# Second-norm output in three buffers, two expert casts and the ws2 load moved to other places in the software DMA queue

### Which function is being tuned?

```python
def reference(x, ...):                       # x: (2, 8192, 1024) float32
    x = x + _layernorm(_L0_attn_ref(_layernorm(x), wq, wk, wv, wg, wo))
    x = x + _layernorm(_L0_ffn_ref(_layernorm(x), gate_w, gate_b, We1, be1, We2, be2, We3, be3,
                                   ws1, bs1, ws2, bs2, ws3, bs3))
    return x

# attention: q, k, v = x @ w.T in 16 heads of 64, rope on q and k, retention with a decay
#   per head (gamma) under a causal mask, no softmax; out * silu(x @ wg.T) @ wo.T
# ffn: a softmax gate chooses 2 of 16 experts (2 of 4 groups first) for each token
    h  = silu(xf @ We1[e] + be1) * (xf @ We3[e] + be3)        # 1024 -> 512
    y  = sum over the chosen experts of weight * (h @ We2[e] + be2)
    z  = silu(xf @ ws1 + bs1) * (xf @ ws3 + bs3) @ ws2 + bs2  # shared expert, 1024 -> 1024
    return y + z
```

### Which lines change?

`x2_bf` becomes one of three buffers, used in turn; the other two lie in the space of `combine_fm`, which is written in the shared stage. ScalarE waits for the transpose of the tile three before and for that tile's store, which has a semaphore per buffer; VectorE waits for those stores before it writes `combine_fm`. SyncE reloads an `xtile` slot one own tile later than before, after that tile's two stores are issued. Of the eight expert casts of the own stage six stay there (tiles 0, 2, 5, 7, 10 and 12), and two are issued behind the `ws1`/`ws3` pieces. The `ws2` load goes from there to behind the first four weight gathers, which is the start of the expert stage.

```diff
--- before.py
+++ after.py
@@ -29,6 +29,7 @@
 SBUF_END = 229376
 WNAMES = ("wq", "wk", "wv", "wg", "wo")
 XR = 6
+OWN_CASTS = (0, 2, 5, 7, 10, 12)
 YR = 6
 BIG = 1.0e30
 LANES = 4
@@ -171,6 +172,11 @@
     def at(tile):
         return nc.lookup_mloc(tile).addr
 
+    x2_alt = nc.alloc_sbuf_tensor_at("x2_alt", [128, 2, D], BF16, offset=at(combine_fm))
+
+    def x2_at(t):
+        return x2_alt[:, t % 3 - 1, :] if t % 3 else x2_bf[:, :]
+
     A.off = route_base
     GT = {n: A.alloc(f"gt_{n}", [128, NT, E], F32) for n in ("p", "s", "a", "b", "c", "d")}
     GS = {n: A.alloc(f"gs_{n}", [128, NT, 4], F32) for n in ("m1", "m2", "gs", "k", "w")}
@@ -305,7 +311,7 @@
         s_bn3, s_var3, s_nmr3, s_x2 = sem("ln3_bn"), sem("ln3_var"), sem("ln3_nmr"), sem("x2_tm")
         s_gl, s_gmx, s_gexp, s_comb = sem("gate_logits"), sem("gate_max"), sem("gate_exp"), sem("comb_ready")
         s_ct, s_cev = sem("comb_tr"), sem("combine_ready")
-        s_xc, s_x2d = sem("expert_cast"), sem("x2_stored")
+        s_xc, s_x2d = sem("expert_cast"), tuple(sem(f"x2_stored{i}") for i in range(3))
         s_ws13, s_ws2 = tuple(sem(f"ws13_{i}") for i in range(4)), sem("ws2")
         s_su1, s_su3, s_sus, s_suev = sem("su_h1"), sem("su_h3"), sem("su_silu"), sem("su_ready")
         s_cho, s_rank, s_inv = sem("chosen_ready"), sem("rank_mm"), sem("invert_mm")
@@ -361,11 +367,12 @@
             for t in range(NT):
                 b = (NPT + t) % XR
                 sp.wait_ge(s_x2, t + 1)
-                sp.dma_start(out=x2d_t[:, t, :], in_=x2_bf[:, :]).then_inc(s_x2d, 16)
+                sp.dma_start(out=x2d_t[:, t, :], in_=x2_at(t)).then_inc(s_x2d[t % 3], 16)
                 sp.dma_start(out=xscr_t[:, t, :], in_=xtile[:, b, :]).then_inc(s_spill[b], 16)
-                if t + XR < NT:
-                    sp.wait_ge(s_spill[b], 16 * (t // XR + 1))
-                    sp.dma_start(out=xtile[:, b, :], in_=x_own_t[:, t + XR, :]).then_inc(s_x[b], 16)
+                if 0 < t and t - 1 + XR < NT:
+                    c = (NPT + t - 1) % XR
+                    sp.wait_ge(s_spill[c], 16 * ((t - 1) // XR + 1))
+                    sp.dma_start(out=xtile[:, c, :], in_=x_own_t[:, t - 1 + XR, :]).then_inc(s_x[c], 16)
             for t in range(NT - XR, NT):
                 sp.wait_ge(s_spill[(NPT + t) % XR], 16 * (t // XR + 1))
 
@@ -464,14 +471,13 @@
                     if t > 2:
                         pool.wait_ge(s_x2, t - 2)
                     rsqrt(6 + (t - 1) % 2, s_nmr3)
-                if t < NT and t % 2 == 0:
-                    expert_cast(8 + t // 2)
+                if t in OWN_CASTS:
+                    expert_cast(8 + OWN_CASTS.index(t))
                 if t == NT - 1:
                     shared_piece(2)
                     shared_piece(3)
-                if t == NT:
-                    pool.wait_ge(s_ov, 2 * NT)
-                    pool.dma_start(out=ws2[:, :, :], in_=wshr[:, 16:24, :]).then_inc(s_ws2, 16)
+            for e in range(8 + len(OWN_CASTS), E):
+                expert_cast(e)
             off = bass.IndirectOffsetOnAxis
             last_row, last_y = pool.to_reg(E * 128 - 1), pool.to_reg(2 * TCORE - 1)
 
@@ -487,7 +493,8 @@
                                         in_offset=off(ap=tokx[:, k:k + 1], axis=0)).then_inc(s_xg[j % 3], 16)
 
             pool.wait_ge(s_xc, 16 * E)
-            pool.wait_ge(s_x2d, 16 * NT)
+            for k in range(3):
+                pool.wait_ge(s_x2d[k], 16 * len(range(k, NT, 3)))
             for t in range(NT - XR, NT):
                 pool.wait_ge(s_spill[(NPT + t) % XR], 16 * (t // XR + 1))
             pool.wait_ge(s_tok, 1)
@@ -496,6 +503,8 @@
                 tokens(j)
             pool.wait_ge(s_su3, 32)
             weights(3)
+            pool.wait_ge(s_ov, 2 * NT)
+            pool.dma_start(out=ws2[:, :, :], in_=wshr[:, 16:24, :]).then_inc(s_ws2, 16)
             for j in range(3, 5):
                 pool.wait_ge(s_xgT, j - 2)
                 pool.wait_ge(s_xg[j % 3], 16)
@@ -657,7 +666,7 @@
                     half("wk", xf, bank_pair(t, 1)[hf], hf).then_inc(s_ok, 1)
                 if t > 1:
                     pe.wait_ge(s_x2, t - 1)
-                    to_tbank("x", t - 2, x2_bf)
+                    to_tbank("x", t - 2, x2_at(t - 2))
                 if t > 0:
                     pe.wait_ge(s_tbe, tuse["m", t - 1])
                     wo_half(t - 1, mT.ap().rearrange("p c n -> p (c n)"), 0)
@@ -683,7 +692,7 @@
             pe.wait_ge(s_m, 2 * NT)
             to_tbank("m", NT - 1, m_tm)
             pe.wait_ge(s_x2, NT - 1)
-            to_tbank("x", NT - 2, x2_bf)
+            to_tbank("x", NT - 2, x2_at(NT - 2))
             pe.wait_ge(s_tbe, tuse["m", NT - 1])
             wo_half(NT - 1, mT.ap().rearrange("p c n -> p (c n)"), 0)
             wo_half(NT - 1, mT.ap().rearrange("p c n -> p (c n)"), 1)
@@ -714,7 +723,7 @@
             for t in range(NT - 1):
                 logits(t)
             pe.wait_ge(s_x2, NT)
-            to_tbank("x", NT - 1, x2_bf)
+            to_tbank("x", NT - 1, x2_at(NT - 1))
             shared_up(2)
             pe.wait_ge(s_tbe, tuse["x", NT - 1])
             logits(NT - 1).then_inc(s_gl, 1)
@@ -876,10 +885,12 @@
                     shared_silu(1)
                 if t > 0:
                     act.wait_ge(s_nmr3, t)
-                    if t > 1:
-                        act.wait_ge(s_tb, tuse["x", t - 2])
-                        act.wait_ge(s_x2d, 16 * (t - 1))
-                    act.activation(x2_bf[:, :], xtile[:, (NPT + t - 1) % XR, :], AF.Identity,
+                    if t == 2:
+                        act.wait_ge(s_brow, 3)
+                    if t > 3:
+                        act.wait_ge(s_tb, tuse["x", t - 4])
+                        act.wait_ge(s_x2d[(t - 1) % 3], 16 * ((t - 1) // 3))
+                    act.activation(x2_at(t - 1), xtile[:, (NPT + t - 1) % XR, :], AF.Identity,
                                    bias=nmr[:, 6 + (t - 1) % 2, :], scale=rstd[:, 6 + (t - 1) % 2, :]).then_inc(s_x2, 1)
             from_tbank("x", NT - 1, Xln2_fm[:, :, (NT - 1) * 128:NT * 128])
             shared_silu(2)
@@ -1209,6 +1220,8 @@
             step(dve.tensor_scalar(widx_f[:, :], owner[:, :], 128.0, pcol[:, :], ALU.mult, ALU.add))
             step(dve.scalar_tensor_tensor(widx[:, :], same.ap().rearrange("p l i -> p (l i)"), 4096.0, widx_f[:, :], ALU.mult,
                                           ALU.add))
+            for k in range(1, 3):
+                dve.wait_ge(s_x2d[k], 16 * len(range(k, NT, 3)))
             for k, bank in enumerate((pT, pQT)):
                 dve.wait_ge(s_ct, k + 1)
                 dve.tensor_copy(combine_fm[:, k * 1024:(k + 1) * 1024].rearrange("p (c n) -> p c n", n=128),
```

### What does the profiler show before the change?

The page is one execution under the profiler, slowest core; times in us unless marked ns, Lnnn a source line. Parts: engine busy times, 40 slices in busy tenths (PEclk is TensorE's granted clock), DMA queues, the critical chain, the costliest instruction groups (busy, mean ns, idle before and its releaser), DMA issues.

```text
span 1440.5 us, 23116 instructions; the slowest of 8 cores (1389.2 to 1440.5 us)
## 1 busy us (share of the span) xinstructions
PE 1241.1 (86%) x7869; PEld 623.6 (43%) x7869; DVE 847.1 (59%) x1345; ACT 405.5 (28%) x465; POOL 326.1 (23%) x534
## 2 busy tenths in 40 slices
PE   0679999999999998898899958999779988998773
PEld 0335555555554454454454524444335444444221
DVE  0558888888887787687787736622222222222787
ACT  0212222222222334334333412122223332232122
POOL 0201111111111121122212220012344444342223
PEclk9989999999999999999999979999999999999997
DMA  9988898988971774675476497074786578586992
GB/s 188 207 198 110 147 159 145 158 148 150 156 132 15 111 92 99 132 107 100 117 147 110 69 153 132 1 285 192 255 248 234 151 252 304 175 235 206 282 387 119
DMA packets 55728, 238.01 MB, mean 165 GB/s; under 512 B 13487, under 2 KB 22063, under 8 KB 50368
## 3 DMA queue, kind: packets, MB, share of 16 engines
q0 software_dynamic: 29184, 152.93, 54.7%
q1 hardware_dynamic: 24128, 75.22, 15.6%
q10 hardware_dynamic: 2304, 8.39, 1.4%
HBM read 357.15 MB, written 95.94 MB: 315 GB/s over the span
## 4 chain that ended last, share of the span: by engine, by line
PE 51%; DMA 24%; DVE 12%; issue 6%; SPq 4%; ACT 2%; POOL 1%; DVEq 0%; POOLq 0%; ACTq 0%
PE pS L537 12%; DMA wring<-wxbf,widx 10%; DMA x2d<-x_bf 8%; PE pA L537 7%; PE pB L537 7%; PE pS L759 4%; PE pS L705 3%; DMA xtile<-x_pre 3%; DMA ws<-wshr 3%; PE pT L532 3%; PE pA L759 2%; PE pB L759 2%; PE pO L780 2%; PE pKT L780 2%; DVE bnb L943 2%
## 5 line engine op out<-in xcount | busy, mean ns | idle before, releaser
L537 PE MATMUL pS<-wvT,xlnfm 128*128 128x512 bf16 x848 | 193.5, 382 | 0.0
L404 POOL TENSOR_SCALAR ve<-mv 128x1 f32<-128x1 f32 x112 | 37.3, 333 | 651.1 <-DVE mv L946 650.9
L537 PEld LDWEIGHTS pS<-wvT,xlnfm 128*128 128x128 bf16 x848 | 81.3, 98 | 88.8 <-issue 2.4
L480 POOL DMA_INDIRECT wring<-wxbf,widx x47 | 47.3, 1007 | 271.9 <-PE pKT L780 123.7
L537 PE MATMUL pA<-wkT,xlnfm 128*128 128x512 bf16 x424 | 101.8, 384 | 1.4 <-ACT xlnfm L825 1.4
L537 PE MATMUL pB<-wkT,xlnfm 128*128 128x512 bf16 x424 | 100.3, 379 | 0.0
L759 PE MATMUL pS<-wring,XgT 128*128 128x512 bf16 x368 | 89.1, 386 | 0.0
L943 DVE BATCH_NORM_STATS2 bnb<-xtile 128x6 f32<-128x512 f32 x80 | 55.0, 687 | 52.6 <-DMA vdec_sb<-vdec 39.4
L818 ACT ACTIVATE xln_bf<-xtile,nmr,rstd 128x1024 bf16<-128x1024 f32 x64 | 78.7, 1231 | 10.0 <-POOL nmr L409 10.0
L1240 DVE TENSOR_TENSOR htm<-pB,h 128x512 bf16<-128x512 f32 x24 | 16.6, 692 | 103.3 <-PE pB L759 103.3
L1233 DVE COPY Yb<-pKT 128x512 f32<-128x512 f32 x47 | 32.5, 692 | 69.7 <-PE pKT L780 69.7
(11 more groups left out here) (330 smaller groups left out, 2400.2 us busy)
## 6 DMA issues: line engine op xcount, KB each, us to landing
wxbf<-wexp POOLq DMA_DIRECT2D x16, 3072.0 KB, 32.7
xtile<-x_pre SPq DMA_DIRECT2D x48, 512.0 KB, 17.2
xtile<-x_own SPq DMA_DIRECT2D x16, 512.0 KB, 4.0
xscr<-xtile SPq DMA_DIRECT2D x16, 512.0 KB, 9.5
ya<-ysc SPq DMA_DIRECT2D x16, 512.0 KB, 15.2
yb<-ysc SPq DMA_DIRECT2D x16, 512.0 KB, 17.7
out<-obuf ACTq DMA_DIRECT2D x16, 512.0 KB, 6.9
x2d<-x_bf SPq DMA_DIRECT2D x16, 256.0 KB, 8.3
```

The lines of the kernel that those rows point to most:

```text
L537: last = pe.matmul(bank, xf[:, ch * 128:(ch + 1) * 128], wT[wname][:, ch, hf * 512:(hf + 1) * 512], start=(ch == 0), stop=(ch == 7))
```

### What were the times without the change?

| what | us |
|---|---|
| time, median of 3 runs | 1434.73 (1427.97 to 1466.27) |
| profiled execution, time | 1442.2 |
| span of its slowest core (core 5) | 1440.5 |
| spans of the 8 cores | 1389.2 to 1440.5 |
| TensorE busy in the slowest span | 1241.1 (86%) |
| chain that ended last: TensorE, DMA, VectorE | 51%, 24%, 12% |

### Faster or slower?

New time over old: 1.009, so slower.

The changed kernel took 1454.14 us in the median of 21 runs (lowest 1440.97), the kernel before 1441.78 us beside it (lowest 1426.43). The ratio is 1.009, 95% interval 1.0059 to 1.0121: slower by 0.9%, some 13 us. In some executions of either kernel the cores of one die ran at a lower clock, and the ratios leave those out. Forecast were 1425 us, and a gain.

The account below looks back on a forecast made before the run. TensorE was taken to set the own stage's pace, held up by ScalarE's waits for slow x2d stores. About -15 + 9 = -6 us on runs around 1431 gave 1425 us, 1406 to 1444 in 8 of 10 cases.

Parts of the forecast that it names:

- the 15 us taken off for them: Own stage: with three x2 buffers, ScalarE's slow-store waits stop holding up TensorE; 15 us off, from 13 us lost in three tile pairs.
- The later reload of x costs nothing; it still has about two tiles.: Own stage: reloading an x slot one tile later was put at no cost, with about two tiles of slack left.
- The two casts moved to the shared stage are worth 0.: Shared stage: the casts need about 58 us in a nearly idle queue; first gathers wait, but three load in time; 0.
- its longest wait: TensorE's longest wait for ScalarE's mT, 12.1 us, thought at the own stage's end before late ws1/ws3 pieces; removal gives little.
- the 28 named as the upper bound: Own stage: TensorE's waits for ScalarE's mT, 28.1 us in all, as the most the buffers could gain.
- ws2, in front of a token gather, shows a third to a half of its 25.1 us, 8 to 10, in the expert stage.: Expert stage: the load stands ahead of token gather 3 and the next weight gathers, costing +8 to +10 us.
- -15 + 9 = -6: Whole kernel: about 15 us gained in the own stage, 9 lost to ws2, on runs around 1431 us, giving 1425.
- The other side, -13 + 25 + 10 = +22: Strongest slower case: ws2 shows whole and casts hold up first gathers some 10 us; about 1456; slower by over 2%: 0.08.

### Why was the prediction wrong?

The cause of the slowdown is the new place of the `ws2` load: moved alone, in an otherwise unchanged kernel, it cost as much as the whole change, 1.0092 (1.0049 to 1.0134) against 1.009 (1.0059 to 1.0121), and with it put back the changed kernel took 0.9937 of the time before (0.9905 to 0.9969). Nothing paid for this loss because of the later reload of x: the gain forecast for the own stage did not come, 381.3 us before and 380.6 after, the mean of eight cores, and with the reload alone put back in the changed kernel it came, 368.0 us.

Point by point:

- *Three buffers for x2 take away ScalarE's waits for slow stores, and TensorE's behind them.* Right as a mechanism: the 67.6 us of waits for x2d stores on core 5 are gone, and the own tile under a cast runs in 24 us. By themselves the buffers did not bring the 15 us taken off for them; see the casts below.
- *"The later reload of x costs nothing; it still has about two tiles."* This is the step that failed: it had the slack wrong, and cost the own stage 12.6 us. On core 5 the reload was issued at 512.5 us and VectorE was ready for it at 537.5 (it waited 7.8 us, until 545.3): about one tile, 25 us, not two. The reload went out 3.7 us after a cast had been issued (508.8 us), behind two stores, and took 32.7 us. With the order of before, a slot is refilled a tile earlier against the same deadline: with only the reload put back, this slot's reload went out at 495.1 us, ahead of the cast, and landed at 498.4. Where a cast was under way, SyncE there held the reload for 29 us until its store had landed, nobody waited for it, and the own stage averaged 368.0 us instead of 380.6.
- *The two casts moved to the shared stage are worth 0.* Right that they held up no gather: on every core the first weight gather waited for the routing's `tokx` on VectorE, with the casts landed at least 10 us before. In the mean the shared stage went from 134.0 to 135.2 us. On core 2, the slowest after the change, it took 143.6 us, 9.6 of them a wait of TensorE for the last `ws1`/`ws3` piece, whose packets ran until 882.3 us while those of the late casts had begun at 861.2; whether the casts delayed it, no run shows. Wrong that they bring nothing: with the three buffers alone, and a cast still at tile 14, the own stage stayed at 380.9 us, since the `ws1`/`ws3` pieces stand behind that cast in the queue and TensorE waited 15.2 us for them on the slowest core. The forecast saw such an end for its longest wait alone, and that end took the whole gain. Buffers and casts together brought the own stage to 367.8. The 15 us are near the 13.5 gained there in the mean, but partly by chance: they were read from core 5, the worst of the eight, which alone gained 28.8 us (397.4 to 368.6), about the 28 named as the upper bound.
- *ws2, in front of a token gather, shows a third to a half of its 25.1 us, 8 to 10, in the expert stage.* Right in mechanism, too small in size: in three pairs of kernels that differ only in that load's place the expert stage lost 13.1, 13.5 and 14.7 us. The visible part is one token gather of 256 KB that landed after 25.2 us, a wait of 9.4 us on TensorE, and a few matmuls at the lower clock after it. The 25.1 us are no measure of the load alone, as they run from issue to landing and take in what stood ahead in the queue: after the change its packets on core 5 ran for some 11 us (from 987.6 us), and a wait nearly as long showed. With the load two transfers further down, behind the token gathers, the expert stage took 338.0 us instead of 344.5.
- *The sum.* -15 + 9 = -6 was forecast; on the stage means it was -0.7 in the own stage, +1.2 in the shared, +11.5 in the expert and +1.1 in the last stage. With the reload free the change would have come out near 0 and not at -6: two times of the changed kernel with the reload alone put back were 1430.89 and 1434.13 us, beside 1435.46 for the kernel before. The range reached to 1444 us and the median was 1454; of the 29 us between 1425 and 1454, 11 are the kernel before, which took 1441.78 us here and was put at 1431, and 18 the change. The other side, -13 + 25 + 10 = +22 with `ws2` whole and gathers held up by casts, was named at 1456 (from 1431 it would be 1453). That it lies next to the 1454 is chance: the change cost 12 us on 1442, and no gather waited for a cast.

With the buffers and the new cast places kept, and `ws2` and the reload where they were, the kernel took 0.9874 of the time before (0.9809 to 0.9938). Not tried: the new cast places without the buffers; so how the 13.5 us divide when the casts come first is open.

### What carries over to other kernels?

When a buffer is freed earlier or refilled later, count the slack of the refill from its issue to its reader in the trace, and compare it with the transfer's time under the heaviest traffic there (32.7 us under a cast), not with its median (4.0 us before, over ten reloads). A big load in a queue that also carries small gathers can delay the gather issued behind it by the whole time of its own packets (some 10 us here); look for a gap in which nothing behind it is needed soon. Taking away a wait moves the engine on to the next transfer sooner: look at what that one stands behind.

### What did the runs show of the hardware?

A gather of 256 KB, issued 0.9 us behind a 2 MB load on the same queue, landed 25.2 us after its issue, as late as the load itself (25.2 us median for it). The packets of that core show the order: those of the weight gather ahead began at 977.7 to 987.2 us, those of the load at 987.6 to 997.8, those of the token gather from 998.1. On cores 0 and 7 the three follow one another in the same way, the load with some 10 us. With the load behind it in the queue, TensorE's wait for this gather was 1.7 us on core 5 instead of 9.4. So the queue of GpSimd acted as a line here, and a small transfer did not pass a large one; the load was some 10 of the 25.2 us, and most of the rest lay ahead of it.

The Trainium skill, "DMA: Bandwidth & Descriptors", section "Two DMAs through the same engine are not ordered", says that within one queue of one DMA engine descriptors start in order, though a later one may finish before an earlier one has written; the trace agrees on the start, by these packets.

A transfer on SyncE's own queue wasn't spared either: an x reload of 512 KB took 32.7 us while a cast of the software queue was under way, against a median of 4.0 us for the ten reloads of the kernel before, which all went out when no cast was under way. The cast's packets on core 5 began at 511.4 to 537.2 us, and no packet of 4 KB, the size of those of the reload and of the store of u ahead of it, began on SyncE's queue between 505 and 540.2.
